# Products that nobody reads, put into three waits of TensorE

### What does this kernel compute?

```python
x = x + L0(_gn(x))     # attention over tokens, then two Fourier layers with norms
x = x + L1(_gn(x))     # gated triangle product

# in L0, after the attention
attn = instance_norm(attn + tokens, ...)      # "norms of y"
h0 = instance_norm(attn, norm2_w, norm2_b)
h1 = fno_layer(h0, mix_wr[0], ..., norm=True, act=True)
h2 = fno_layer(h1, mix_wr[1], ..., norm=True)
out = instance_norm(h2, mon_w, mon_b) + attn

# in L1, on g = _gn(x), the second group norm
a = sigmoid((g @ Wa1 + ba1) * (g @ Wa2 + ba2))
b = sigmoid((g @ Wb1 + bb1) * (g @ Wb2 + bb2))
z = einsum('bikc,bkjc->bijc', a, b)
return sigmoid(g @ Wg + bg) * (_ln(z) @ Wz + bz)
```

### What does the change do?

A helper writes `n` products of the identity with a 128x512 table into a bank of set `A` whose last content has been read and that the next products there overwrite. It is called with 5 products ahead of the norms of y, 6 ahead of the transposes, and 3 and 2 around the small product of the second group norm. Each call but the last has a wait for that bank ahead of it.

```diff
             with pe.Fori(0, BATCH) as b:
+                def keep_busy(bank, n):
+
+                    for _ in range(n):
+                        mm(bank[:, :], ident, inv1[:, :], start=True, stop=True, skip_group_check=True)
+
...
+                pe.wait_ge(act_done.sem, act_done.emptied(b, group_unit("y", 6, 3)))
+                keep_busy(A(0), 5)
                 for k, at in enumerate((slice(0, N), slice(N, 2 * N))):
                     n = VU("rows", k)
                     pe.wait_ge(rows_ready.sem, rows_ready.at(b, k + 1))
...
+                pe.wait_ge(act_done.sem, act_done.free(b, AU("x2t")))
+                keep_busy(A(AU("x2t")), 6)
                 for g in range(TILES):
                     n = AU("x2t", g)
                     pe.wait_ge(x2_ready.sem, x2_ready.at(b, g + 1))
...
+                pe.wait_ge(act_done.sem, act_done.free(b, AU("abx")))
+                keep_busy(A(AU("abx")), 3)
                 n = VU("gn2")
                 pe.wait_ge(gn2_ready.sem, gn2_ready.at(b, 1))
                 pe.wait_ge(vec_done.sem, vec_done.free(b, n))
                 mm(V(n)[:, 0:2], K("quad"), sm[:, 40:42], start=True, stop=True).then_inc(vec_full.sem, 1)
+                keep_busy(A(AU("abx")), 2)
                 n = VU("bias")
                 pe.wait_ge(w2_ready.sem, w2_ready.at(b, 1))
```

### Where does the old version spend its time?

How to read it: one execution, slowest core, us unless ns; L and a number is a source line. 1 busy time by engine, 2 the same in 40 slices (tenths; PEclk the granted TensorE clock), 3 DMA queues, 4 the chain that set the end, 5 groups by cost and what they waited for, 6 DMA issues and landing times.

```text
span 889.5 us, 19018 instructions
## 1 busy us (share of the span) xinstructions
PE 754.3 (85%) x7220; PEld 522.3 (59%) x7220; DVE 553.3 (62%) x1022; ACT 451.1 (51%) x890; POOL 77.3 (9%) x64
## 2 busy tenths in 40 slices
PE   5979999798978965989789899996799796768992
PEld 4748776355654543378577587643566463635782
DVE  4974446575766799575610624557568559956765
ACT  4843426615551778455258434452456238954640
POOL 0000000000100000004720000000011000000166
PEclk9989999989999989899979999997999999889996
DMA  8758000003980000014368900000079200000044
GB/s 233 224 225 347 1 1 2 1 0 54 180 150 0 15 1 1 1 49 142 162 237 285 414 9 2 1 1 0 2 143 185 55 1 3 1 0 2 1 179 201
DMA packets 41583, 78.09 MB, mean 88 GB/s; under 512 B 1424, under 2 KB 34448, under 8 KB 35088
## 3 DMA queue, kind: packets, MB, share of 16 engines
q1 hardware_dynamic: 39184, 60.03, 18.8%
q0 software_dynamic: 2304, 16.78, 10.3%
HBM read 56.61 MB, written 20.19 MB: 86 GB/s over the span
## 4 chain that ended last, share of the span: by engine, by line
PE 55%; issue 23%; DVE 15%; POOL 3%; ACT 3%; DMA 1%; POOLq 0%; DVEq 0%; SPq 0%; ACTq 0%
PE bank_v L763 4%; PE bank_v L788 4%; PE bank_a L533 3%; PE bank_v L681 3%; PE bank_v L510 3%; PE bank_a L478 3%; POOL big L1254 3%; PE bank_v L954 3%; PE bank_a L510 2%; PE bank_a L494 2%; PE bank_v L439 2%; PE bank_v L455 2%; DVE big L1696 2%; DVE bn L1586 2%; PE bank_a L663 2%
## 5 line engine op out<-in xcount | busy, mean ns | idle before, releaser
L1254 POOL TENSOR_TENSOR big<-big 128x512 f32<-128x512 f32 x44 | 63.1, 1462 | 327.6 <-DVE big L1766 327.6
L881 PE MATMUL bank_a<-cst,big 128*128 128x128 f32 x256 | 43.6, 312 | 26.8 <-DVE big L1696 25.4
L1766 DVE TENSOR_TENSOR big<-bank_a,big 128x512 f32<-128x512 f32 x64 | 40.9, 683 | 37.7 <-PE bank_a L979 37.7
L1136 ACT ACTIVATE big<-bank_a,gs 128x512 f32<-128x512 f32 x64 | 38.8, 689 | 36.6 <-PE bank_a L494 36.6
L1659 DVE COPY h1w<-bank_v 128x512 f32<-128x512 f32 x64 | 41.4, 686 | 25.4 <-PE bank_v L788 24.7
L1247 POOL DMA_DIRECT2D big<-x x16 | 14.0, 874 | 479.8 <-DVE big L1665 479.8
L881 PEld LDWEIGHTS bank_a<-cst,big 128*128 128x128 f32 x256 | 32.5, 159 | 39.3 <-issue 22.1
L1111 ACT ACTIVATE za<-big 128x512 f32<-128x512 f32 x64 | 40.2, 629 | 27.1 <-DVE big L1570 13.0
L954 PEld LDWEIGHTS bank_v<-wgs,big 128*128 128x128 f32 x384 | 43.8, 192 | 9.1 <-issue 9.1
L954 PE MATMUL bank_v<-wgs,big 128*128 128x128 f32 x384 | 46.1, 278 | 0.0
L1696 DVE SCALAR_TENSOR_TENSOR big<-big,sm 128x512 f32<-128x512 f32 x64 | 44.4, 739 | 0.3
(11 more groups left out here) (397 smaller groups left out, 1717.0 us busy)
## 6 DMA issues: line engine op xcount, KB each, us to landing
big<-x SPq DMA_DIRECT2D x16, 1024.0 KB, 16.6
big<-x POOLq DMA_DIRECT2D x16, 1024.0 KB, 8.1
out<-big SPq DMA_DIRECT2D x16, 1024.0 KB, 3.9
za<-x SPq DMA_DIRECT2D x16, 512.0 KB, 4.0
zb<-x SPq DMA_DIRECT2D x16, 512.0 KB, 4.7
head_tables<-big SPq DMA_DIRECT2D x1, 3328.0 KB, 29.3
big<-head_tables SPq DMA_DIRECT2D x1, 3328.0 KB, 12.5
col<-cols SPq DMA_DIRECT2D x1, 933.0 KB, 5.8
```

The lines of the kernel that those rows point to most:

```text
L881: last = tr(A(n)[:, N * j:N * j + N], big2[:, at:at + N], ident)
L1254: tt(dst, dst, tile_rows(big1, g), ALU.add).then_inc(out_pool.sem, 1)
L1766: tt(tile_rows(big1, k), A(n)[:, :].rearrange("p (e n) -> p e n", e=2), tile_rows(big1, k), ALU.mult)\
```

### How fast was the old version?

| what | before |
|---|---|
| time, median of 3 runs | 897.92 us (890.18 to 898.0) |
| time of the profiled execution | 891.2 us |
| its span | 889.5 us |
| mean granted TensorE clock | 0.942 |
| TensorE busy | 754.3 us (85%) |
| VectorE busy | 553.3 us (62%) |
| ScalarE busy | 451.1 us (51%) |
| chain that ended last: TensorE / waiting for nothing seen / VectorE / ScalarE | 55% / 23% / 15% / 3% |
| VectorE scaling and adding of a tile ahead of its transposes (L1696) | 64 times, 739 ns each |
| transposes of those tiles (L881) | 256 times, 312 ns each, 26.8 us idle before them |
| idle before the `x2t` transposes, batch 1 | last product ends about 316.6 us, first transpose about 322.3 us |

### Faster or slower?

Faster: a run takes 0.61% less time than it did.

| what | before | after |
|---|---|---|
| time, median of 22 runs each | 898.02 us (890.18 to 906.32) | 891.57 us (887.01 to 903.21) |
| ratio after / before | | 0.9939, 95% interval 0.9916 to 0.9962 |
| profiled execution, its span | 891.2 us, 889.5 us | 889.98 us, 888.3 us |
| mean granted clock in it | 0.942 | 0.957 |
| TensorE busy | 754.3 us | 777.5 us |

The change makes the kernel 0.61% faster, some 5.5 us. Ratios leave disturbed runs out.

What follows compares the result with a forecast made beforehand. TensorE was taken to idle behind serial VectorE and ScalarE chains, its clock falling in the gaps. Gains of 2.5, 0.9 and 0.1 us make 3.5 us a batch, 7 us for two: 891 us, range 884 to 898.

Steps and rivals of the forecast that it cites:

- The group norm, forecast 2.5 us a batch: Second group norm: first products of layer 1 gain 0.9 + 1.0 us, small products beside them about 0.6 us.
- The added products delay nothing: At all three places: products ending inside the gap add nothing to the chain, or some tenths of a microsecond.
- The transposes, forecast 0.1 us: Transposes: paced by VectorE's 739 ns a tile, so added products ahead give nearly nothing, 0.1 us a batch.
- The norms of y, forecast 0.9 us a batch: First mixing products behind y: half the time would save 1.5 us, counted as 0.9 us a batch.
- one doubt: Behind the norms of y: the clock may fall again in about five microseconds with little work; 0.9 us counted, not 1.5.
- the largest term: Second group norm: full clock behind the gap was to save 2.5 us a batch.
- the term for y: Mixing behind the norms of y: a faster clock was to save 0.9 us a batch.

### Why was the prediction right, and where a step of it missed?

**The main cause.** The second group norm leaves TensorE with 0.38 us of work in 5.0 us (351.82 to 356.80 us of the kernel before), its clock fell from 1.00 to 0.50 there, and the products of layer 1 behind it, on which ScalarE, VectorE and the first transposes wait, ran at half speed. With five products of 512 columns in that wait the clock stayed at 1.00. From the group norm's last sums to those transposes the kernel took 10.3 us in place of 12.9 and 13.0 us, 5.3 us over both batches; the kernel as a whole became 0.61% of 898 us shorter, 5.5 us. With these products alone the ratio was 0.9944; without them, and with the others kept, 1.0026. With products of one column in their place, which left most of the wait empty, the clock fell and the stretch took 12.5 and 13.5 us.

The Trainium skill's page "TensorE: Matmul & The Clock Gate", section "What's actually happening", says that "the default state is throttled, and activity releases the throttle". The traces agree: with the added products in the wait the granted clock was 1.00 from 354 to 360 us, and in the kernel before it was 0.50 from 356 us on.

**The group norm, forecast 2.5 us a batch: right, 2.6 and 2.7.** The sum by terms in batch 1: the two sets of products 0.87 and 0.88 us, the third set behind them 0.2 us, the small products 0.4 and 0.3 us, together 2.65.

**The added products delay nothing: right.** From the group norm's small product to the bias products it took 2.20 us (353.49 to 355.69), against 2.19 before (354.61 to 356.80). Two products end just as the reciprocal and the scaling of the weights do. The five ahead of the norms of y took 4.46 us, where some 5 were forecast.

**The transposes, forecast 0.1 us: right in kind, nothing gained.** Their whole stretch took 33.22 us before and after. They ran at full clock from the start and then waited for VectorE, which needs 740 ns a tile and adds statistics beside. With the products at the group norm alone they started at half clock, and their stretch was the same to a tenth. The wait ahead of them was 6.34 us in the kernel before (316.60 to 322.94 us), and not the 5.7 us taken for it; the six products took 5.42 us.

**The norms of y, forecast 0.9 us a batch: the step that missed; next to the trace of before it gave nothing.** The prediction weighed one doubt, that the clock might fall again in the light stretch ahead of the mixing. It did, to 0.50 by 181.5 us. But it took for granted that the mixing products at half clock cost the kernel their lost time, as the chain that ended last puts them there. They don't. The last mixing products wait for VectorE's last sum, and VectorE makes its eight terms and two sums without a pause. The timeline of VectorE in the kernel after, batch 1, and then in the kernel before:

```profile
179.46 1.23 DVE L1638 TENSOR_TENSOR zb<-za,col 128x1024 f32<-128x1024 f32 x1
...
186.53 1.22 DVE L1648 TENSOR_TENSOR za<-za 128x1024 f32<-128x1024 f32 x1
...
190.06 1.23 DVE L1648 TENSOR_TENSOR za<-za,zb 128x1024 f32<-128x1024 f32 x1
```

```profile
180.43 1.23 DVE L1626 TENSOR_TENSOR zb<-za,col 128x1024 f32<-128x1024 f32 x1
...
191.02 1.23 DVE L1636 TENSOR_TENSOR za<-za,zb 128x1024 f32<-128x1024 f32 x1
```

From the first term to the end of the last sum it is 190.06 + 1.23 - 179.46 = 11.83 us; before, 180.43 to 192.25, 11.82 us; then four records of the mixing, 2.00 us, in both. Half clock at the start only uses up time in which TensorE would wait for a term later on. With the light stretch filled by two more products the clock stayed at 1.00 up to and through the mixing, and the time from the first mixing product to the variance's was still 13.1 us. VectorE's rows were in the trace of before, where the prediction read only the chain.

This slack has an end: in a kernel with the group norm's products alone the clock was 0.50 for the first 4.5 us of one mixing, in place of 3.1 us before, and that mixing took 13.5 us. So in an execution of that kind the products ahead of the norms of y may be worth some 0.4 us, an estimate from that one pair of traces.

The Trainium skill's page "VectorE: DVE Perf Modes", section "The TRN2 errata — SBUF-src ops pay a fixed extra latency per instruction", gives an fp32 addition of two tensors (N + 151) / 0.96 ns for N elements a partition. As an estimate from that page, 1024 elements take 1.22 us. The trace agrees for these sums, 1.22 and 1.23 us.

**The sum.** 7 us were forecast, 2.5 + 0.9 + 0.1 in each batch; 2.65 + 0 + 0 in each is 5.3 us, and the measured 891.57 us lies 0.6 us from the predicted 891. The total came out close because the largest term was right; the term for y was wrong. That it came so close is in part luck, since the stretches account for 5.3 us, and the medians differ by 6.5 us.

### What carries over to other kernels?

Idle TensorE time costs twice where its clock falls: price the products behind the gap at the clock that the windows show, and fill the gap with products that occupy TensorE through it and end before the next real one is due. It pays only where those products are what the next engine waits for; read the timeline of the engine that feeds them, and if that one works without a pause to the end of the stage, half clock costs nothing there as long as TensorE still catches up before its last result (here after 3.1 us of half clock it did, after 4.5 us it was 0.4 us late). The chain of waits alone doesn't tell this, since it counts TensorE as busy through the short waits between its products.

### What did the runs show of the hardware that was not expected?

- In two stretches with little work the clock fell: in the kernel after, from 179.0 to 181.5 us, where TensorE was busy for 0.66 of 2.5 us (0.82, then 0.50), and with one-column products, where 0.73 us of them were followed by 2.22 us without work (1.00 up to 359.5 us, then 0.69, then 0.50).
- Runs of one kernel differ in their clock: those of the kernel before near 890 us had a mean granted clock of 0.942, those near 898 us 0.931.
- A single pair of traces can't show a gain of this size by its spans: with the clock falling at other places from trace to trace, the same stretch behind the second layer's mixing took 11.7 us in the trace of before and 14.4 in that of after, and the medians differed by 6.5 us where the spans differed by 1.2.
